# Two thought chains in a macaron block on 8 cores: last-token attention first, kept weight blocks, a cast on chip

**Profiler page.** The page is one execution under the profiler, slowest core; times in us unless marked ns, Lnnn a source line. Parts: engine busy times, 40 slices in busy tenths (PEclk is TensorE's granted clock), DMA queues, the critical chain, the costliest instruction groups (busy, mean ns, idle before and its releaser), DMA issues.

```text
span 5118.6 us, 67920 instructions; the slowest of 8 cores (5071.0 to 5118.6 us)
## 1 busy us (share of the span) xinstructions
PE 3857.7 (75%) x20616; PEld 1585.6 (31%) x20616; DVE 2745.6 (54%) x3386; ACT 2212.7 (43%) x3206; POOL 447.1 (9%) x950
## 2 busy tenths in 40 slices
PE   0465656777721789888868998988898989599887
PEld 0122222222300344444423433333333333243333
DVE  1101111111102777777578887776776767268777
ACT  0101101111100344444489988777787777023332
POOL 2000000000001111111000000000000000023232
PEclk9977777898855899999999999999999999799998
DMA  9999998999998355545171237877878777812222
GB/s 165 225 228 231 232 224 252 336 337 334 335 276 189 110 149 157 151 148 158 65 178 54 76 134 257 296 271 254 290 274 296 265 267 256 197 66 104 110 109 89
DMA packets 210940, 1042.74 MB, mean 204 GB/s; under 512 B 17944, under 2 KB 63056, under 8 KB 116896
## 3 DMA queue, kind: packets, MB, share of 16 engines
q1 hardware_dynamic: 157728, 864.25, 47.7%
q0 software_dynamic: 48256, 140.58, 18.3%
q10 hardware_dynamic: 4608, 33.56, 1.9%
HBM read 969.18 MB, written 226.49 MB: 234 GB/s over the span
## 4 chain that ended last, share of the span: by engine, by line
PE 31%; DMA 22%; DVE 16%; another core or an unknown queue 14%; issue 6%; ACT 6%; POOL 2%; SPq 1%; POOLq 1%; DVEq 0%; ACTq 0%
DMA win<-d2bf 9%; PE pS L1714 7%; PE pO L1728 6%; PE pM L1746 6%; PE pg L1614 5%; DMA win<-d1bf 5%; DMA xs<-xa 4%; DVE bst L1262 4%; PE pA L1586 3%; ACT pP L1107 3%; DMA d2bf<-win 2%; PE pj L1684 2%; DVE uu L1339 1%; DVE x2t L1351 1%
## 5 line engine op out<-in xcount | busy, mean ns | idle before, releaser
L1107 ACT ACTIVATE pP<-pS,ebias 128x512 bf16<-128x512 f32 x2048 | 1272.9, 690 | 309.5 <-PE pS L1714 283.7
L1427 DVE TENSOR_TENSOR acc<-acc,pP 128x1024 f32<-128x1024 f32 x768 | 939.6, 1223 | 310.8 <-ACT pP L1107 273.8
L1714 PE MATMUL pS<-qr,kr 128*128 128x512 bf16 x2048 | 667.8, 389 | 140.2 <-ACT pP L1107 110.1
L1728 PE MATMUL pO<-pP,vr 128*128 128x512 bf16 x2048 | 623.0, 386 | 0.1
L1746 PE MATMUL pM<-wbig,encT 128*128 128x512 bf16 x2048 | 604.2, 387 | 24.7 <-DVE encT L1441 12.4
L1614 PE MATMUL pg<-wbig,xfm 128*128 128x512 bf16 x2048 | 584.5, 450 | 0.9 <-DVE xfm L1282 0.9
L1003 ACT ACTIVATE sg<-pg 128x512 bf16<-128x512 f32 x128 | 76.4, 598 | 1022.3 <-PE pg L1616 999.1
L1614 PE MATMUL pg<-wbig,xf 128*128 128x512 bf16 x2048 | 485.1, 392 | 2.3 <-DVE xf L1486 2.3
L1586 PE MATMUL pA<-win,t2fm 128*32 128x512 bf16 x2048 | 185.0, 445 | 378.2 <-DMA win<-d2bf 238.8
L1586 PE MATMUL pA<-win,tfm 128*32 128x512 bf16 x2304 | 199.5, 433 | 342.1 <-DMA win<-d1w 188.1
L1684 PE MATMUL pj<-wbig,xf 128*128 128x512 bf16 x2048 | 454.2, 380 | 0.0
(11 more groups left out here) (161 smaller groups left out, 3664.9 us busy)
## 6 DMA issues: line engine op xcount, KB each, us to landing
win<-d1bf SPq DMA_DIRECT2D x224, 1024.0 KB, 10.9
win<-d2bf SPq DMA_DIRECT2D x224, 1024.0 KB, 12.6
xt<-x ACTq DMA_DIRECT2D x32, 1024.0 KB, 13.0
win<-d1w POOLq DMA_DIRECT2D x32, 1024.0 KB, 63.7
d1bf<-win SPq DMA_DIRECT2D x32, 1024.0 KB, 12.6
win<-d2w POOLq DMA_DIRECT2D x32, 1024.0 KB, 62.5
d2bf<-win SPq DMA_DIRECT2D x32, 1024.0 KB, 12.6
x2t<-x SPq DMA_DIRECT2D x32, 1024.0 KB, 6.5
```

The source lines that it names most:

```text
L1107: e.activation(pP[:, J % 4, i * 512:(i + 1) * 512], pS[kt % 3][:, :], AF.Exp, bias=ebias[:, 0:1], scale=1.0).then_inc(a_ex, 1)
L1427: e.tensor_tensor(acc[:, :], acc[:, :], pP[:, J % 4, :], ALU.add).then_inc(v_acc, 1)
L1714: e.matmul(pS[kt % 3][:, :], kr[:, sl, i * 128:(i + 1) * 128], qr[:, sl, :, h, :], start=True, stop=True).then_inc(p_s, 1)
L1728: q = e.matmul(pO[u % 2][:, :], vr[:, sl, kt, :], pP[:, J % 4, i * 512:(i + 1) * 512], start=(kt == 0), stop=(kt == TT - 1))
```

**Old kernel.**

- Median of 3 runs (lowest to highest): 5176.2 us (5118.81 to 5200.16)
- Profiled execution, its own time: 5119.66 us
- Span of the profiled core (core 1): 5118.6 us
- Stage 1, up to the last vector copy: to 1622 us
- First projection matmul of stage 2: 1688 us
- Stage 3, first block of the chain: about 3000 us
- Last output projection ends, then drain of GpSimd's queue: 4431.22 us, 24.32 us
- First gate matmul of stage 4: 4482 us
- One bf16 block load (page, DMA issues): 1024.0 KB
- HBM read, written: 969.18 MB, 226.49 MB

**Computes.**

```
def layer(x):                      # x: 16 x 2048 tokens x 2048, fp32
    x = x + 0.5 * ffn(layernorm(x))
    x = x + attn(layernorm(x))
    return x + 0.5 * ffn(layernorm(x))

def ffn(x):                        # same weights both times
    thought = layer_norm(x)[:, -1, :] @ agg_w + agg_b      # last token only, [2048]
    for _ in range(4):
        t = gelu(layer_norm(thought) @ d1_w + d1_b)         # 2048 -> 8192
        thought = thought + (t @ d2_w + d2_b)               # 8192 -> 2048
    broadcast = (thought @ bc_w + bc_b)[:, None, :]
    out = x + sigmoid(x @ gate_w + gate_b) * broadcast      # every token
    return layer_norm(out)

def attn(x):                       # 16 heads, 4 kv heads, head size 128, no mask
    q, k, v = rms_norm(x @ wq), rms_norm(x @ wk), x @ wv
    q, k = rope(q), rope(k)
    return softmax(q @ k.T / sqrt(128)) @ v @ out_kernel
```

**Patch.** In stage 1 the fp32 blocks of the first step are loaded in halves of 128 rows into four staging buffers; VectorE casts one half and ScalarE the other. From block 72 the chain has 6 slots, and blocks 18 to 31 of d2 are loaded in the second step into space that other tiles have left (the gate weights' among it) and stay for the third and fourth. The gate's 128 chunks end at block 112, 105 of them before block 72. The query weights are loaded into the gate weights' place after the kept blocks there were last used. In stage 3 the chain starts at J = 16, with an attention of the two last tokens alone ahead of it, whose result is added to the last tokens of the first ffn; a block takes 2.75 steps. The last four tiles' pieces have 16 places in place of 8. In stage 2 VectorE's order is changed. At the barriers GpSimd signals with a memset in place of a drain. The bias of the softmax's exp becomes a constant.

```diff
-CHAIN_FROM = 298
+CHAIN_FROM = 16
 NBLK = 8 + KSTEPS * 64 + 8
 FIRST = 72
-NW = (7, 4)
+NW = (4, 4)
+RING = (6, 4)
 GATE_FROM = 12
+GATE_LAST = 112
+KEPT = range(18, 32)
+PART = len(KEPT) // 2
...
+def kept(f, L):
+    stage, ks, i = block(L)
+    return KEPT.index(i) if f == 0 and stage == "d2" and ks and i in KEPT else None
...
+        if L % 4:
+            yield ("idle",)
         yield ("block", L)
...
+def last_token_steps():
+    for g in range(2 * NKV):
+        yield ("lscore", g)
+        yield ("idle",)
+        yield ("idle",)
+        yield ("lvalue", g)
+    yield ("lred",)
+    yield ("idle",)
+    yield ("lsum",)
+    yield ("lquot",)
+    yield ("idle",)
+    yield ("lout",)
+    yield ("idle",)
+    yield ("idle",)
+    yield ("ladd",)
+STEPS = (list(chain_steps()), list(last_token_steps()) + list(chain_steps()))
...
+def load_plan(f):
+    at = {L: [] for L in range(-1, NBLK)}
+    todo = [L for L in range(FIRST if f == 0 else 0, NBLK)
+            if kept(f, L) is None or block(L)[1] == 1]
+    for L in range(-1, NBLK):
+        while todo:
+            before = SLOT_BEFORE.get((f, todo[0]))
+            if kept(f, todo[0]) is not None:
+                ready = L > GATE_LAST
+            else:
+                ready = (f == 1 or L >= FIRST - 2) if before is None else before <= L
+            if not ready:
+                break
+            at[L].append(todo.pop(0))
+    return at
...
-            upto = L - GATE_FROM + 1
+            upto = -(-105 * (L - GATE_FROM + 1) // (FIRST - GATE_FROM))
         else:
-            upto = 60 + -(-(total - 60) * (L - FIRST + 1) // 160)
+            upto = 105 + -(-(total - 105) * (L - FIRST + 1) // (GATE_LAST - FIRST + 1))
...
+        def home(f, L):
+            i = kept(f, L)
+            if i is None:
+                slot = WIN[f, L][0] if (f, L) in WIN else L % NW[f]
+                return spaces[f]["win"][:, slot, :, :] if slot < NW[f] else stgb[:, slot - NW[f], :, :]
+            if i < 8:
+                return wbig[:, 2 * i:2 * i + 2, :]
+            if i == 8:
+                return sg[:, :, :]
+            if i == 9:
+                return xfm[:, :, :, :].rearrange("p n k t -> p n (k t)")
+            return xtb[:, i - 10, :, :] if i < 12 else stgb[:, i - 10, :, :]
...
+        def wait_unit(e, L, a):
+            u = 2 * L + a
+            e.wait_ge(d_unit[u % 4], 16 * (u // 4 + 1))
+            if L >= NW[0]:
+                e.wait_ge(p_win, L - NW[0] + 1)
+            if L - NW[0] >= 8:
+                wait_stored(e, L - NW[0])
...
+        def end_phase_pool(e, k):
+            e.memset(lnt[:, 0:1], 0.0).then_inc(phase, 1)
             e.wait_ge(phase, 5 * k)
...
+                def load_units(L):
+                    for a in range(2):
+                        u = 2 * L + a
+                        if L >= 2:
+                            e.wait_ge((v_cast, a_cast)[a], L - 1)
+                        e.dma_start(stg[:, u % 4, :], block_fp32(L)[:, a, :]).then_inc(d_unit[u % 4], 16)
+                def store(L):
+                    e.wait_ge(v_cast, L + 1)
+                    e.wait_ge(a_cast, L + 1)
+                    e.dma_start(block_bf16(L), home(f, L)).then_inc(d_dst[L % NW[0]], 16)
+                def load_last_kv(g):
+                    s, kv = divmod(g, NKV)
+                    if g >= 3:
+                        e.wait_ge(p_lval, g - 2)
+                    e.dma_start(t["win"][:, g % 3, 0, :], kd[s, kv]).then_inc(d_lkv[g % 3], 16)
+                    e.dma_start(t["win"][:, g % 3, 1, :], vd[s, kv].rearrange("p i d -> p (i d)")).then_inc(
+                        d_lkv[g % 3], 16)
...
+                        if f == 0 and step[1] + 4 < FIRST:
+                            load_units(step[1] + 4)
+                        if f == 0 and 8 <= step[1] + 2 < FIRST:
+                            store(step[1] + 2)
+                        for L in LOADS_AT[f][step[1]]:
+                            load(L)
...
-                    if q >= 8:
-                        e.wait_ge(d_to[q % 8], 16)
-                    elif q % 4 == 0:
+                    if q == 8:
+                        e.wait_ge(p_s, 2 * NJ)
+                        e.wait_ge(p_pv, NJ)
+                    elif q < 8 and q % 4 == 0:
...
-                for q in range(8):
+                for q in range(16):
                     load_piece(q)
                 for q in range(16):
                     store_piece(q)
-                    if q + 8 < 16:
-                        load_piece(q + 8)
                     for _ in range(8):
                         next(chain, None)
                 for _ in chain:
                     pass
-                for i in range(8):
-                    e.wait_ge(d_to[i], 32)
+                e.wait_ge(d_to, 256)
...
-                        if q == NT * 4 - 1:
-                            e.wait_ge(p_g, NT * 4)
-                            e.dma_start(wbig[:, :, :], qkv_[:, :, :]).then_inc(d_wb, 16)
+                e.wait_ge(p_win, 8 + 64 * (KSTEPS - 1) + 32 + KEPT[7] + 1)
...
+                def cast(L):
+                    wait_unit(e, L, 0)
+                    e.tensor_copy(home(0, L)[:, 0, :], stg[:, (2 * L) % 4, :]).then_inc(v_cast, 1)
...
                 mix(1)
+                empty_x(0)
                 finish(1)
                 mix(2)
                 tables()
-                empty_x(0)
                 e.wait_ge(a_tab, 2)
                 for n in range(NT + 1):
+                    if n:
+                        e.wait_ge(g_rms, n)
+                        rope(n - 1, 0)
+                        rope(n - 1, 1)
                     if n + 2 < NT:
                         finish(n + 2)
                     if n + 1 < NT:
                         empty_x(n + 1)
-                    if n:
-                        e.wait_ge(g_rms, n)
-                        rope(n - 1, 0)
-                        rope(n - 1, 1)
                     if n + 3 < NT:
...
+                    if kind == "lscore":
+                        s, kv = divmod(key, NKV)
+                        if key == 0:
+                            e.wait_ge(d_lq, 32)
+                        else:
+                            e.wait_ge(a_lexp, key)
+                        e.wait_ge(d_lkv[key % 3], 32 * (key // 3 + 1))
+                        ql = t["win"][:, 3, s, :].rearrange("d (h t) -> d h t", t=128)
+                        for i in range(TT):
+                            c = (key % 2) * 64 + i * 4
+                            q = e.matmul(acc_bank[:, c:c + 4], t["win"][:, key % 3, 0, i * 128:(i + 1) * 128],
+                                         ql[:, kv * 4:kv * 4 + 4, 127], start=True, stop=True)
+                        q.then_inc(p_lscore, 1)
+                    elif kind == "lvalue":
+                        e.wait_ge(a_lexp, key + 1)
+                        for i in range(TT):
+                            c = key * 64 + i * 4
+                            q = e.matmul(acc_bank[:, 128 + key * 4:132 + key * 4],
+                                         t["win"][:, key % 3, 1, i * 128:(i + 1) * 128], t["hb"][:, c:c + 4],
+                                         start=(i == 0), stop=(i == TT - 1))
+                        q.then_inc(p_lval, 1)
+                    elif kind == "lsum":
+                        e.wait_ge(v_last, 2)
+                        e.matmul(acc_bank[:, 192:224], ones1[:, :], t["tnb"][:, 0:32], start=True,
+                                 stop=True).then_inc(p_lval, 1)
+                    elif kind == "lout":
+                        e.wait_ge(v_last, 4)
+                        e.wait_ge(d_wb, 32)
+                        enc = t["tfm"][:, :, :, :].rearrange("p a b c -> p (a b) c")
+                        for h in range(NH):
+                            for j in range(4):
+                                q = e.matmul(acc_bank[32 * j:32 * j + 32, :], enc[:, h, :],
+                                             wbig[:, h, j * 512:(j + 1) * 512], start=(h == 0),
+                                             stop=(h == NH - 1), tile_position=(0, 32 * j))
+                        q.then_inc(p_u, 1)
```

More of the change, by code:

```diff
@@ L104, in chain_steps @@
     yield ("out",)
-STEPS = list(chain_steps())
+def last_token_steps():
[14 more added lines that the diff above has]
+STEPS = (list(chain_steps()), list(last_token_steps()) + list(chain_steps()))
 def window_loads():
-    out, counts = {}, {}
+    out, before = {}, {}
+    counts = {}
     for f in range(2):
+        last, r = {}, 0
         for L in range(NBLK):
-            key = L % NW[f], cast_block(f, L)
-            counts[key] = counts.get(key, 0) + 16
-            out[f, L] = L % NW[f], key[1], counts[key]
-    return out
-WIN = window_loads()
+            if kept(f, L) is not None:
+                continue
+            if L < FIRST:
+                slot = L % NW[f]
+            else:
+                slot = r % RING[f]
+                r += 1
+            before[f, L] = last.get(slot)
```

(91 more changed lines are left out.)

122 lines of the change are left out of this document (79 added, 43 removed).

**Estimate beforehand.** Transfers were taken to bound stage 1 and TensorE attention; savings of 90, 50, 40 and 30 us summed to 210 off the profiled 5119 us, about 4965 from the 5176 us median, taken as 4950, range 4840 to 5080 us.

**Effect.** The edit saved 4.3% of the run time.

The changed kernel takes 4907.76 us (median of 4 runs, 4902.01 to 4955.69) beside 5151.41 us of the kernel before (4 runs). Runs in which the cores of one die had a lower clock and took longer are left out of every ratio; here the ratio is 0.9568, 95% interval 0.9464 to 0.9672. The profiled span is 4911.7 us after 5118.6 us.

What follows compares the result with a forecast made beforehand.

Steps and rivals of the forecast that it cites:

- the kept blocks: Stage 1, last two steps: 14 blocks kept on chip remove 28 loads of 1 MB, about 90 us less at 327 GB/s.
- moving the query weights' load out of the chain's time: Stage 1's tail: the 16 MB load leaves it, worth up to 50 us; counted as 20, since it competes with stage 2's start.
- the gate's earlier place: Stage 1: the gate pushed forward makes TensorE the limit for a while after block 72, 20 us lost.
- The cast on chip: Stage 1: fp32 cast moves from queue to VectorE and ScalarE, bytes from HBM unchanged; counted as nothing.
- The warning of a much slower kernel: Stage 1: each of 64 cast blocks takes 5 us longer, 320 us in all, about 5270 us; slower was given 0.05.
- stage 1 with its border: Sum of the stage 1 terms and the border to stage 2: about 90 us less.
- 80.6 us of waits for the rotation: Stage 2: TensorE's waits for rotated queries, in 30 pieces; rotation before the next tile's layer norm gains 50 us of them.
- Attention: Stage 3: bound by TensorE; spread chain's gains minus the last tokens' attention, net 40 us less.
- the spread of the chain: Stage 3: steps below 128 hide some 15 us of chain matmuls; slower loads remove about 50 us of block waits.
- the last tokens' attention: Stage 3: the added attention of the last tokens costs about 25 us.
- the drain of 24.3 us: Last border: the drain goes; together with the last four tiles' pieces 30 us less.
- the last four tiles' pieces: Last border: these pieces no longer wait for one another; together with the drain of 24.3 us 30 us less.

**Why the prediction was right, and where its steps missed.**

Forecast were 4950 us within 4840 to 5080 us; measured 4907.76 us, ratio 0.9568. The profiled spans differ by 206.9 us where the sum of the forecast was 210. The direction was right, and so was the step that was to give most, the kept blocks. That the sum came out so close is luck: several other steps missed by 20 to 40 us each, both ways. In means over the 8 cores the kept blocks gave about 83 us, the rest of stage 1 and its border 28 us, stage 2 25 us, attention 62 us and the last border 7 us.

**The main cause.** Stage 1 is bound by bytes, and 28 loads of 1 MB of weights that stay on chip need not be made. With the kept blocks alone given up the kernel took 5011.44 us, ratio 0.9738, it read 978.62 MB from HBM in place of 949.26, and the first chain was done 82 to 85 us later than in three other kernels on the same chip whose stage 1 is that of the changed kernel. During the stretch without the gate the DMA engines were busy all the time at 318 GB/s, and TensorE for 175 of 520 us. The forecast said about 90 us for this step. The Trainium skill's page "HBM Reference", section Specifications (TRN2), gives about 358 GB/s as a core's share of its memory when both cores of a pair stream; the rows here, 316 to 327 GB/s in the stretches of stage 1 without casts by the queue and with all 8 cores streaming, lie a tenth under that.

**The rest of stage 1.** Forecast were 20 us gained by moving the query weights' load out of the chain's time, and 20 us lost by the gate's earlier place. The second did not come: with no kept blocks and the query weights loaded early, the chain was done at 1600 us with the gate early and at 1604 us with the gate as before. The first came to about 10 us, within an uncertainty of 25. With no kept blocks the chain was done at 1572 us with the late load and at 1600 us with an early one; these are from two chips, and the first of them took some 22 us more in stage 1, so the load was worth about 50 us there. About 40 of these were paid back at the border, which was 101 us long in place of 62, mostly because TensorE waited 42.8 us for the key and value weights and 16.7 us with the early load. The cast on chip was counted as nothing, and that held: with cast and slots alone left of the change, the chain was done at 1604 us, in the kernel before at 1602 us, and both kernels read 969.18 MB. The warning of a much slower kernel, 5 us more for each cast block, did not come true.

One term was not in the sum: in the kernel just named, which also has the change's order of VectorE in stage 2, the border was 18 us shorter than before (59 us after 77, from the chain's end to the first projection matmul). VectorE copies the first transposed tokens ahead of the rotation's tables there, and TensorE's wait of 30.4 us for these copies is gone. By the trace this order is the reason; no run tried it alone. So stage 1 with its border gave 111 us where 90 were forecast.

**Stage 2.** 50 us were forecast from 80.6 us of waits for the rotation. With VectorE's order put back the stage was 26 us longer in the mean, as long as in the kernel before. The failed step is the size: the wait at the head of the list was taken as if nothing stood behind it. With the new order TensorE's transposes wait 8.1 us for the rotation but 61.3 us for the copies of the next tile's transposed tokens, which VectorE now makes behind the rotation. The waits shrank by only some 16 us in all; TensorE's matmuls took another 13 us less, at a granted clock of 0.96 in place of 0.94.

**Attention.** 40 us were forecast, 63.2 us measured. The sum had 65 us for the spread of the chain (15 hidden, 50 of waits for blocks) and 25 us for the last tokens' attention. With the chain started late, in two steps a block, the score matmuls took 73 us longer, with 72.2 us of waits for blocks in place of 0.7 but also 31 us less of waiting for the last tokens' values. With the last tokens' attention left out they took 36 us less; in the changed kernel one wait of 40.2 us for the values stands there. The step that failed is a term that was left out: the exp's bias as a constant, which took an exp from 689 to 592 ns and is named in the last sentence on the change. With the bias from a tile again the kernel took 4979.07 us, ratio 0.9666, and the score matmuls took 39 us longer. The Trainium skill's page "ScalarE: Activation LUTs", section What ACT_TABLE_LOAD costs, states that each pointer operand of 128x1 adds about 93 ns to an activation; this trace agrees with 97 ns. The parts hide each other a little: late chain and bias tile together cost 98 us and not 112, and 98 - 36 = 62 us is the difference measured in the mean over the 8 cores.

**The last border.** 30 us were forecast from the drain of 24.3 us and from the last four tiles' pieces, which no longer wait for one another; the stretch from the last score matmul to the first gate matmul went from 128.8 to 122.3 us, 6.5 us. From the last score matmul to the last output projection it was 76.7 us before and 64.5 us after (74.5 and 64.9 in the mean over the cores), some 10 us that are put down to the pieces but were not tried alone. With the drain put back the border was only 3 to 4 us longer, since another wait stood behind it: without the drain the output norm's vectors landed 44 us after their issue. The step that failed is the drain's price, taken as its whole duration.

The timed medians differ by more than the profiled spans, 243.7 us after 206.9. By the ratio of 0.9568 it is some 220 us, and its interval, about 170 to 275 us, covers both.

**What to carry to other kernels.**

In a stage whose DMA engines are always busy, count bytes: here blocks that stay on chip were worth their transfer time, while the cast on chip and an earlier place for other work were worth nothing, and a load moved behind the stage was mostly paid back by what waited for it there. A wait at the head of a list, or a drain on the chain that ended last, is an upper bound; ask what the engine would wait for next. Here 80.6 us of waits were worth 25 us, and a drain of 31 us was worth 3 to 4. Read every line of the diff that touches an operation with thousands of instances: 97 ns off each of 2048 exps was worth 39 us, as much as all of attention was forecast to give. And compare a stage only between kernels that ran on the same chip: the same stage 1 differed by 20 us between two.

**What the runs showed of the hardware that was not expected.**

- An exp of 128x512 with its bias from a 128x1 tile took 689 ns, and 592 ns with a constant; of the some 197 us of work that this takes from ScalarE, 39 us came out of the time.
- With the cast from fp32 by the queue, and with a plain fp32 load and the cast on chip, stage 1 took the same time (1602 and 1604 us), though the records show 229 and 310 GB/s for the two. The GB/s count what is written, 1.05 MB for each block of 2 MB of fp32 that the casting queue loaded, so such a queue seems slower than it is.
- The drain of GpSimd's queue took 24.32 us before and 30.92 us when put back, with a load of 4 MB of fp32 just issued. Without it the time went to the next transfers behind that load: the output norm's vectors, which landed after 44.03 us (at most 14.9 and 21.3 us with the drain). Whether they wait for the load's bytes or for its place in the queue was not tried.
- The same stage 1 was done at 1467 us in one profile and at 1487 to 1490 us in three others, taken on one chip, means over 8 cores. The kernel before, too, was slower on that chip, at its fastest 5143.61 us after 5114.18 and 5118.81 us elsewhere. Only the stage bound by transfers shows it: the projection and score matmuls of kernels that left these stages as changed agree with the changed kernel within 2 us.
